# Layer 3's last conv with its third relation scored from weights made in layer 1, and one softmax over all three relations

## The chip, the cores and the metric

One core of a Trainium2 chip runs the whole program. Its engines are TensorE (PE, matmuls), VectorE (DVE), ScalarE (ACT), GpSimd (POOL) and SyncE (SP, which here issues nearly all DMAs). The metric is the device time of one execution in microseconds (us), lower is better; three runs of the kernel before are shown.

## The reference

Four graph networks follow one another on 128 nodes with 768 features and 2048 edges; each adds its result to `x` and normalises. The change touches the second network (layer 1 in the kernel's count), where only memory and engine time are borrowed, and the last one (layer 3), two relational attention convs:

```python
def rgat_conv(x, W, q, k, b, src, dst, etype, heads, out_ch, n_nodes):
    xr = jnp.einsum('nd,rdf->rnf', x, W)          # three relations
    oi = xr[etype, dst]
    oj = xr[etype, src]
    qi = oi @ q
    kj = oj @ k
    alpha = jax.nn.leaky_relu(qi + kj, NEG_SLOPE)
    m = jax.ops.segment_max(alpha, dst, num_segments=n_nodes)
    e = jnp.exp(alpha - m[dst])
    z = jax.ops.segment_sum(e, dst, num_segments=n_nodes)
    a = e / (z[dst] + EPS)
    msg = (a[:, :, None] * oj.reshape(-1, heads, out_ch)).reshape(-1, heads * out_ch)
    return jax.ops.segment_sum(msg, dst, num_segments=n_nodes) + b

h = rgat_conv(x, W1, q1, k1, b1, ..., 4 heads of 192)
h = elu(h)
out = rgat_conv(h, W2, q2, k2, b2, ..., 1 head of 768)      # the last conv
x = layernorm(x + out)
```

## The kernel before

The kernel holds everything in on-chip memory and streams the weights. Every engine has one list of instructions written out by hand, and the engines wait for each other on named semaphores (`ev("name")`). DVE's `done` and `step` make DVE wait for its own instruction before it goes on.

**Weights.** SP loads the weights as chunks of 128 x 3 x 768 numbers (1152 KB) into eight `raw` slots, in one fixed order, and waits with each chunk until its slot is free (`used`). Other loads stand in the same list at fixed chunks: at layer 2's first chunk SP waits until all one-hots are made (`oh_made`) and issues six row loads (`load_arow`) into `G`.

**Split products.** A chunk in `SPLIT` is split into a high part (ACT, `hi`, a copy in a shorter format) and a low part (DVE, `lo`, the difference). PE multiplies a half chunk in nine matmuls of 384 columns (`split_half`). Four slots hold the parts, so `hi` waits until PE has finished the half chunk four places earlier in the list. Chunks outside the list are multiplied in full precision (`dense`), where each matmul appears as two instructions.

**Layer 1's edge tiles.** For each of 16 tiles of 128 edges PE gathers node values by one-hot matrices (`gather`, 8 matmuls), ACT scales them, applies relu and makes a high part (`r_hi`), DVE makes the low part (`r_lo`), and PE adds both into the target nodes (`scatter`, 4 matmuls). PE's order is gather t, scatter t - 2. DVE makes the last one-hots behind tiles 0 and 1. `G` holds the edges' indices until then and lies idle until layer 2's rows come.

**Layer 3's first conv** scores four heads by transposing each relation's product and multiplying it with q and k (`xr_scores`); `scores3(r)` on DVE copies the dots, waits until PE has spread them over the columns (`spread_r`), and adds. Filler matmuls (`keep_busy`) stand on PE where it waits for the softmax.

**Layer 3's last conv.** PE makes relation 0 in the banks `HP` and relation 1 in `SB` from split chunks, then relation 2 in `HP` in full precision. ACT copies each product into `G[:, r, :]`. DVE multiplies it with the q and k rows in `G[:, 4:6, :]` and sums (a dot of 768 columns each), PE spreads k's dot (`spread2`), DVE makes the scores and their lowest, ACT the exponentials, DVE weights them by edge counts, PE turns them (`turn2`) and sums with `G` (`sum2`). Relations 0 and 1 go through this while relation 2 is multiplied. Relation 2 goes through a second round when its product is there, and the two softmaxes are joined by a rescaling factor (`rescale`, `early_scale`). The two sums stand in `TP` (early) and `HP` (late), and DVE adds both to `X` (`residual`), followed by the layer norm and the store, half by half.

Of the kernel before, what the change touches and what calls it, by code (L numbers as in the profile page):

```python
# [43 lines left out]
def build(nc, io, out):  # L44
    ctx = ExitStack()
    with ctx:
# [69 lines left out]
        r = REL - 1  # L116
        SPLIT[-8:-8] = [(L3W[1, r, a], h) for h in range(2) for a in range(2)]
# [36 lines left out]
        run3 = sb("run3", [P, 8])  # L154
# [124 lines left out]
        RN = REL * P  # L279

# [100 lines left out]
        def _(sp):  # L381
# [30 lines left out]
            for n in range(N):  # L412
# [75 lines left out]
        def _(pe):  # L488
# [616 lines left out]
            for r in range(REL - 1):  # L1105
                for a in range(2):
                    product_chunk((HP, SB)[r], 2, r, a)
            def spread2(r0, r1, bank, n):

                pe.wait_ge(ev("qk_out"), n)  # L1110
                for r in range(r0, r1):
                    last = pe.matmul(bank[:, (r - r0) * P:(r - r0 + 1) * P], qkn[:, 9, r:r + 1].broadcast_to((P, P)), ident[:, :],
                                     start=True, stop=True)
                last.then_inc(ev("spread2"), 1)

            def turn2(r0, r1, bank, n):
                pe.wait_ge(ev("weights2"), n)
                for r in range(r0, r1):
                    last = pe.transpose(bank[:, (r - r0) * P:(r - r0 + 1) * P], weight3(H3)[:, r * P:(r + 1) * P], ident[:, :])
                last.then_inc(ev("turned2"), 1)  # L1120

            def sum2(r0, r1, pair, h, n):
                pe.wait_ge(ev("turned2_out"), n)
                for r in range(r0, r1):
                    last = pe.matmul(pair[:, h, 0:HALF], weight3_T(H3)[:, r * P:(r + 1) * P], half(G[:, r, :], h),
                                     start=r == r0, stop=r == r1 - 1)
                last.then_inc(ev("early_sum" if r0 == 0 else "summed_h"), 1)
# [12 lines left out]
            keep_busy(5, SB[:, 1, :])  # L1140
            turn2(2, 3, SB[:, 1, :], 2)
            keep_busy(2, AC[:, 1, :])
            pe.wait_ge(ev("xr_out"), REL + 5)
            for h in range(2):
                sum2(2, 3, HP, h, 2)

        @block.scalar
        def _(act):
# [405 lines left out]
            for a in range(2):  # L1554
                for h in range(2):
                    hi(L3W[2, 1, a], h)
            for r in range(REL):
                if r < REL - 1:
                    act.wait_ge(used, L3W[2, r, 1] + 1)
                    act.activation(cols(G[:, r, :]), two((HP, SB)[r % 2]), ACT.Copy).then_inc(ev("xr_out"), 1)  # L1560
                    continue

                act.wait_ge(ev("lowest2"), 1)
                act.activation(weight3(H3)[:, 0:2 * P], score3(H3)[:, 0:2 * P], ACT.Exp, bias=run3[:, 0:1], scale=-1.0)\
                   .then_inc(ev("exped2"), 1)
                act.wait_ge(ev("xr_half"), 1)
                act.activation(half(G[:, r, :], 0), HP[:, 0, 0:HALF], ACT.Copy).then_inc(ev("xr_out"), 1)
            act.wait_ge(ev("turned2"), 1)
            act.activation(weight3_T(H3)[:, 0:2 * P], AC[:, 1, 0:2 * P], ACT.Copy).then_inc(ev("turned2_out"), 1)

            act.wait_ge(ev("qk_out"), 5)
            act.activation(half(G[:, REL - 1, :], 1), HP[:, 1, 0:HALF], ACT.Copy).then_inc(ev("xr_out"), 1)
            act.wait_ge(ev("lowest2"), 2)
            act.activation(weight3(H3)[:, 2 * P:RN], score3(H3)[:, 2 * P:RN], ACT.Exp, bias=run3[:, 3:4], scale=-1.0)\
               .then_inc(ev("exped2"), 1)
# [6 lines left out]
        def _(dve):  # L1582
# [128 lines left out]
            def residual(f, inv):  # L1711
                for h in range(2):
                    dve.wait_ge(ev("summed_h"), 2 * f + h + 1)
                    step(dve.scalar_tensor_tensor(half(X[:, :], h), HP[:, h, 0:HALF], inv, half(X[:, :], h), ALU.mult, ALU.add))
                    stats_half(h, X[:, :])
# [457 lines left out]
```

## Time and profile before

| | us |
|---|---|
| median of 3 runs | 429.12 (429.02 to 430.28) |
| the profiled execution | 429.99 |
| its span, first to last instruction | 428.2 |
| PE busy in the span | 409.8 |
| DVE busy | 290.8 |
| ACT busy | 204.2 |
| mean granted TensorE clock | 0.995 |

The profiled execution is one of its own, so its time differs a little from the median; the span leaves out what lies before the first and after the last instruction. Times in the rows are us from the start of the span. PE's busy time counts matmuls whose ends are modelled, so a full PE is not one at its peak rate.

### The profile page before, as it was taken

The page shows a single profiled execution, that of the slowest core. Times are in us where ns is not written, and L with a number is a line of the kernel's source. Part 1 is how long each engine was busy: PE and PEld are TensorE (multiplying, and loading weights), DVE is VectorE, ACT ScalarE, POOL GpSimd, SP SyncE. Part 2 cuts the span into 40 slices and gives each one's busy share as a digit, 9 for nine tenths or more (in the row PEclk, how much of TensorE's full clock was granted, in tenths as well). Part 3 has the DMA queues.
Part 4 walks back from the last instruction along what each step waited for, and adds up shares of the span by engine and source line. Part 5 has one row for each costly group of instructions (what it writes and reads, how often), then busy time and mean ns, then how long its engine had stood idle before and what let it go on. Part 6 is the DMA issues. An engine that isn't in the chain of part 4 may idle for free.

```text
span 428.2 us, 6075 instructions
## 1 busy us (share of the span) xinstructions
PE 409.8 (96%) x2244; PEld 340.9 (80%) x2244; DVE 290.8 (68%) x584; ACT 204.2 (48%) x313; POOL 7.6 (2%) x19
## 2 busy tenths in 40 slices
PE   6899998999999999999999999999999999999993
PEld 3476868888988866887899999996456989999962
DVE  4854777898899578876584452152688867757765
ACT  2155376677676424654268862101125646555411
POOL 4000000000000000000000000000000000000000
PEclk9999999999999999999999999999999999999997
DMA  8999999999998607999974004494999948600001
GB/s 285 385 400 400 401 402 401 384 402 397 402 403 319 223 2 305 368 402 368 402 273 144 1 2 148 148 323 162 296 329 322 386 183 300 216 2 0 2 1 37
DMA packets 41621, 110.53 MB, mean 258 GB/s; under 512 B 4356, under 2 KB 4977, under 8 KB 41336
## 3 DMA queue, kind: packets, MB, share of 16 engines
q1 hardware_dynamic: 41160, 110.12, 69.3%
q8 instruction: 18, 0.29, 0.3%
q10 hardware_dynamic: 432, 0.02, 0.1%
q14 instruction: 11, 0.09, 0.1%
HBM read 109.74 MB, written 0.39 MB: 257 GB/s over the span
## 4 chain that ended last, share of the span: by engine, by line
PE 60%; issue 19%; DMA 9%; DVE 5%; SPq 3%; ACT 2%; POOL 0%; POOLq 0%; DVEq 0%; ACTq 0%
PE AC L528 7%; PE HP L528 6%; PE AC L512 6%; PE HP L512 5%; PE AC L817 5%; DMA raw<-L_gnn_W_dram 3%; DMA G<-L_gnn_a_dst_dram 3%; PE SB L555 3%; DMA Hs<-L_gnn_agg_b_dram 3%; PE AC L907 2%; PE HP L937 2%; PE SB L955 2%; PE TP L937 2%; PE TP L623 2%; PE TP L898 2%
## 5 line engine op out<-in xcount | busy, mean ns | idle before, releaser
L1597 DVE TENSOR_TENSOR parts<-raw,parts 128x1152 fp32r<-128x1152 f32 (+1 forms) x70 | 89.2, 1309 | 17.2 <-ACT parts L1162 16.5
L1162 ACT ACTIVATE parts<-raw 128x1152 fp32r<-128x1152 f32 (+1 forms) x70 | 76.5, 1123 | 18.4 <-DMA raw<-L_gnn_W_dram 11.7
L528 PE MATMUL HP<-parts 128*128 128x384 f32 x306 | 58.1, 343 | 1.0 <-DVE parts L1597 0.7
L528 PEld LDWEIGHTS HP<-parts 128*128 128x128 f32 x306 | 52.7, 188 | 3.7 <-DVE parts L1597 1.5
L528 PE MATMUL AC<-parts 128*128 128x384 f32 x228 | 43.1, 341 | 0.9 <-DVE parts L1665 0.6
L512 PE MATMUL AC<-raw,elT 128*128 128x384 f32 x128 | 43.3, 486 | 0.0
L512 PE MATMUL HP<-raw,xT 128*128 128x384 f32 (+1 forms) x108 | 41.8, 534 | 0.3 <-ACT xT L1151 0.3
L528 PEld LDWEIGHTS AC<-parts 128*128 128x128 f32 x228 | 39.2, 188 | 2.3 <-DVE parts L1665 0.8
L512 PEld LDWEIGHTS AC<-raw,elT 128*128 128x128 f32 x128 | 23.4, 190 | 14.2 <-issue 0.5
L512 PEld LDWEIGHTS HP<-raw,xT 128*128 128x128 f32 x108 | 19.7, 190 | 16.2 <-issue 9.1
L1625 DVE CUSTOM_DVE_ANT_0 tmp<-Hs,G 128x768 f32<-128x768 f32 (+1 forms) x24 | 20.8, 867 | 13.3 <-ACT Hs L1200 6.5
L1946 DVE TENSOR_TENSOR parts<-tmp,parts 128x768 fp32r<-128x768 f32 x16 | 15.3, 955 | 15.6 <-ACT parts L1423 14.5
L817 PE MATMUL AC<-raw,lay 128*128 128x384 f32 x72 | 24.0, 486 | 0.0
L555 PEld LDWEIGHTS SB<-ident,ones 128*128 128x128 f32 x176 | 21.1, 192 | 1.1
L555 PE MATMUL SB<-ident,ones 128*128 128x128 f32 x176 | 21.4, 275 | 0.0
L817 PEld LDWEIGHTS AC<-raw,lay 128*128 128x128 f32 x72 | 13.5, 190 | 8.2
L1200 ACT ACTIVATE Hs<-HP 128x768 f32<-128x768 f32 (+1 forms) x12 | 8.8, 733 | 20.2 <-PE HP L512 12.9
L1897 DVE TENSOR_TENSOR parts<-raw,parts 128x1152 fp32r<-128x1152 f32 x12 | 15.9, 1353 | 2.0 <-ACT parts L1371 2.0
L623 PEld LDWEIGHTS TP<-att,Hs 128*128 128x128 f32 x128 | 15.7, 191 | 1.0 <-ACT att L1181 0.7
L623 PE MATMUL TP<-att,Hs 128*128 128x128 f32 x128 | 16.3, 275 | 0.0
L1239 ACT ACTIVATE tmp<-tmp 128x768 f32<-128x768 f32 (+1 forms) x12 | 9.3, 773 | 14.0 <-DVE tmp L1661 9.7
L1171 ACT ACTIVATE att<-att,red 128x128 f32<-128x128 f32 x14 | 5.6, 398 | 19.9 <-DVE red L1633 19.9
(283 smaller groups left out, 666.4 us busy)
## 6 DMA issues: line engine op xcount, KB each, us to landing
raw<-L_gnn_W_dram SPq DMA_DIRECT2D x42, 1152.0 KB, 15.0
raw<-L_gnn_W_type_dram SPq DMA_DIRECT2D x12, 1152.0 KB, 11.4
raw<-L_gnn_W_dram SPq DMA_DIRECT2D x16, 768.0 KB, 5.8
raw<-L_gnn_msg_W_dram SPq DMA_DIRECT2D x6, 1152.0 KB, 16.6
raw<-L_gnn_agg_W_dram SPq DMA_DIRECT2D x4, 1152.0 KB, 11.5
G<-L_gnn_a_src_dram SPq DMA_DIRECT2D x10, 384.0 KB, 12.7
G<-L_gnn_a_dst_dram SPq DMA_DIRECT2D x10, 384.0 KB, 13.6
raw<-L_gnn_W_dram SPq DMA_DIRECT2D x6, 384.0 KB, 6.8
```

What stands on the lines that cost most here:

```text
L512: last = pe.matmul(o, left(kt), w[:, j, a:b], start=start and j == 0, stop=stop and j == k - 1)
L528: return pe.matmul(o, x[:, kt * P:(kt + 1) * P], w[:, j, :], start=start and first, stop=stop and final)
L555: pe.matmul(bank[:, 0:P], ones[:, :], ident[:, :], start=True, stop=True)
L623: last = pe.matmul(block_of(TP, k), hbuf(g)[:, k * P:(k + 1) * P], wtT, start=True, stop=True)
L817: last = pe.matmul(o, x[:, c:c + P], half(w[:, j, :], h), start=False, stop=stop and j == 2)
L937: last = pe.matmul(block_of(pair, c), w_of(n)[:, kt % 3, c * P:(c + 1) * P], right[:, kt * P:(kt + 1) * P], start=kt == 0, stop=kt == KT - 1)
L1162: act.activation(hi_of(k), half_of(k), ACT.Copy).then_inc(ev("hi_made"), 1)
L1239: act.activation(tmp[:, 1, 0:c], tmp[:, 1, 0:c], ACT.Exp).then_inc(ev("elu_exp"), 1)
L1597: dve.tensor_tensor(lo_of(k), half_of(k), hi_of(k).bitcast(F32), ALU.subtract).then_inc(ev("lo_made"), 1)
L1625: ins = dve.tensor_tensor_reduce(junk[:, 0:c], hbuf(g), arow(g)[j], 1.0, 0.0, ALU.mult, ALU.add, dot_of(g, j))
L1897: dve.tensor_tensor(type_slot(k, 1), half_3(w_of(L1T[t, a]), h), type_slot(k, 0).bitcast(F32), ALU.subtract)\
L1946: dve.tensor_tensor(el[:, 2 * (t % 2) + 1, :], tmp[:, t % 2, :], el[:, 2 * (t % 2), :].bitcast(F32), ALU.subtract)\
```

## The change

- The third relation's q and k dots of the last conv are no longer made from its product. `x W q` is `x (W q)`: DVE makes the 768 x 2 numbers `wqk` from relation 2's weights and the q and k rows in layer 1 (`turned_weights`, twelve dots of 768 columns), and PE multiplies them with the transposed input at the start of the last conv (twelve instructions of 2 columns).
- For that, SP loads both chunks of relation 2 into `G` and the q and k rows into two `bias` slots, at the second out_W chunk, behind the wait for the one-hots. Layer 2's six rows move from layer 2's first chunk to its third and wait for the twelve dots. Five of the dots stand behind edge tiles 5, 7, 9, 11 and 13, the other seven behind the low parts of out_W.
- Relation 1's last four half chunks are ordered by half, and its dots are made half by half. One low part moves from the last conv into `scores3(2)` of the first one.
- Relation 2's scores come first, then relation 0's, then relation 1's; one lowest, one exponential over 384 columns, one weighting, one turn and one sum over all three relations into `TP`. The second round, the rescaling and the fillers of the last conv go.

```diff
@@ SPLIT
         r = REL - 1
+        SPLIT[-4:] = [(L3W[2, 1, a], h) for h in range(2) for a in range(2)]
...
+        WQ_TILES = (5, 7, 9, 11, 13)
@@ SP
-                if n == L2W1[0, 0]:
+                if n == L1D["out_W", 1]:
                     sp.wait_ge(ev("oh_made"), ET)
+                    for a in range(2):
+                        sp.dma_start(G[:, 3 * a:3 * a + 3, :], chunks[L3W[2, REL - 1, a]]).then_inc(ev("ld_wqk"), 16)
+                    sp.wait_ge(ev("x_biased"), 1)
+                    sp.dma_start(bias[:, 0, :], bc(io["L3_gnn_q2"].rearrange("d a -> (d a)"))).then_inc(ev("ld_wqk"), 16)
+                    sp.wait_ge(ev("ew_dot"), 1)
+                    sp.dma_start(bias[:, 5, :], bc(io["L3_gnn_k2"].rearrange("d a -> (d a)"))).then_inc(ev("ld_wqk"), 16)
+                if n == L2W1[1, 0]:
+                    sp.wait_ge(ev("wqk"), 2 * KT)
                     for g in (G2, G2 + 1, G2 + 2):
                         load_arow(g)
@@ PE, last conv
+            product_chunk(HP, 2, 0, 0)
+            pe.wait_ge(ev("wqk"), 2 * KT)
+            for k in range(KT):
+                if k % 3 == 0:
+                    xt_ready(4, k // 3)
+                last = pe.matmul(AC[:, 0, 0:2], left_x(k), wqk[:, k, :], start=k == 0, stop=k == KT - 1)
+            last.then_inc(ev("qk_dot"), 1)
+            product_chunk(HP, 2, 0, 1)
+            spread2(2, AC[:, 1, :], 1)
+            for h in range(2):
                 for a in range(2):
-                    product_chunk((HP, SB)[r], 2, r, a)
+                    split_half(SB[:, h, 0:HALF], L3W[2, 1, a], h, a == 0, a == 1)
+            spread2(0, AC[:, 0, :], 2)
             pe.wait_ge(ev("xr_out"), REL + 2)
-            xt_ready(4, 0)
-            dense(halves(HP), left_x, L3W[2, 2, 0], range(0, 3), True, False)
-            spread2(0, 2, AC[:, 0, :], 4)
-            xt_ready(4, 1)
-            dense(halves(HP), left_x, L3W[2, 2, 1], range(3, 6), False, True, None, "xr_half")
-            turn2(0, 2, AC[:, 1, :], 1)
-            keep_busy(2, SB[:, 1, :])
-            sum2(0, 2, TP, 0, 1)
-            spread2(2, 3, SB[:, 0, :], 5)
-            sum2(0, 2, TP, 1, 1)
-            keep_busy(5, SB[:, 1, :])
-            turn2(2, 3, SB[:, 1, :], 2)
-            keep_busy(2, AC[:, 1, :])
-            pe.wait_ge(ev("xr_out"), REL + 5)
-            for h in range(2):
-                sum2(2, 3, HP, h, 2)
+            last_product(0, 0)
+            last_product(0, 1, lambda: spread2(1, AC[:, 1, :], 3))
+            pe.wait_ge(ev("xr_out"), REL + 3)
+            last_product(1, 0)
+            last_product(1, 1, turn2)
+            for h in range(2):
+                sum2(h)
@@ PE, new functions (last_product multiplies one half of one chunk of relation 2 in full precision,
@@ with mid() behind the first of its three matmuls)
+            def turn2():
+                pe.wait_ge(ev("weights2"), 1)
+                for r in range(REL):
+                    last = pe.transpose(SB[:, 0, r * P:(r + 1) * P], weight3(H3)[:, r * P:(r + 1) * P], ident[:, :])
+                last.then_inc(ev("turned2"), 1)
+            def sum2(h):
+                pe.wait_ge(ev("turned2_out"), 1)
+                for r in range(REL):
+                    if r == REL - 1:
+                        pe.wait_ge(ev("xr_out"), REL + 5 + h)
+                    last = pe.matmul(TP[:, h, 0:HALF], weight3_T(H3)[:, r * P:(r + 1) * P], half(G[:, r, :], h),
+                                     start=r == 0, stop=r == REL - 1)
+                last.then_inc(ev("summed_h"), 1)
@@ ACT, last conv
+            for h in range(2):
+                for a in range(2):
+                    if h and a:
+                        act.wait_ge(used, L3W[2, 0, 1] + 1)
+                        act.activation(cols(G[:, 0, :]), two(HP), ACT.Copy).then_inc(ev("xr_out"), 1)
                     hi(L3W[2, 1, a], h)
...
+                act.activation(half(G[:, 1, :], h), SB[:, h, 0:HALF], ACT.Copy).then_inc(ev("xr_out"), 1)
+            act.wait_ge(ev("lowest2"), 1)
+            act.activation(weight3(H3), score3(H3), ACT.Exp, bias=run3[:, 3:4], scale=-1.0).then_inc(ev("exped2"), 1)
+            act.wait_ge(ev("xr_half"), 1)
+            act.activation(half(G[:, 2, :], 0), HP[:, 0, 0:HALF], ACT.Copy).then_inc(ev("xr_out"), 1)
             act.wait_ge(ev("turned2"), 1)
+            act.activation(weight3_T(H3), SB[:, 0, 0:RN], ACT.Copy).then_inc(ev("turned2_out"), 1)
+            act.wait_ge(used, L3W[2, 2, 1] + 1)
+            act.activation(half(G[:, 2, :], 1), HP[:, 1, 0:HALF], ACT.Copy).then_inc(ev("xr_out"), 1)
@@ DVE, first conv, scores3(r)
                 done(dve.tensor_copy(qkn[:, 0:8, r], AC[:, 0, 8 * r:8 * r + 8]), "qk_out")
+                if r == REL - 1:
+                    lo(L3W[2, 0, 1], 0)
                 dve.wait_ge(ev("spread3"), r + 1)
@@ DVE, layer 1
+            def turned_weights(i):
+                dve.wait_ge(ev("ld_wqk"), 64)
+                k, j = i // 2, i % 2
+                dve.tensor_tensor_reduce(junk, G[:, k, :], bias[:, 5 * j, :], 1.0, 0.0, ALU.mult, ALU.add, wqk[:, k, j:j + 1])\
+                   .then_inc(ev("wqk"), 1)
+                dve.wait_ge(ev("wqk"), i + 1)
             for t in range(ET):
                 dve.wait_ge(ev("r_hi"), t + 1)
...
                 if t < 2:
                     edge_onehots(8 + 4 * t)
+                if t in WQ_TILES:
+                    turned_weights(WQ_TILES.index(t))
...
                     lo(L1D["out_W", a], h)
+            for i in range(len(WQ_TILES), 2 * KT):
+                turned_weights(i)
@@ DVE, last conv
+            lo(L3W[2, 0, 1], 1)
             for a in range(2):
+                lo(L3W[2, 1, a], 0)
...
+            dve.wait_ge(ev("qk_dot"), REL + 1)
+            done(dve.tensor_copy(qkn[:, 8:10, 2], AC[:, 0, 0:2]), "qk_out")
+            lo(L3W[2, 1, 0], 1)
+            scores2(2, AC[:, 1, :], 1)
+            lo(L3W[2, 1, 1], 1)
             dve.wait_ge(ev("ld_qk2"), 32)
+            dve.wait_ge(ev("xr_out"), REL + 2)
+            for j in range(2):
+                ins = dve.tensor_tensor_reduce(junk3, G[:, 0, :], G[:, 4 + j, :], 1.0, 0.0, ALU.mult, ALU.add, qkn[:, 8 + j, 0:1])
...
+            for h in range(2):
+                if h == 0:
+                    dve.wait_ge(ev("xr_out"), REL + 3)
+                else:
+                    scores2(0, AC[:, 0, :], 2)
+                    dve.wait_ge(used, L3W[2, 1, 1] + 1)
                 for j in range(2):
+                    step(dve.tensor_tensor_reduce(half(junk3, h), SB[:, 1, 0:HALF] if h else half(G[:, 1, :], h), half(G[:, 4 + j, :], h),
+                                                  1.0, 0.0, ALU.mult, ALU.add, alph[:, 0, 2 * h + j:2 * h + j + 1]))
+            done(dve.tensor_tensor(qkn[:, 8:10, 1], alph[:, 0, 0:2], alph[:, 0, 2:4], ALU.add), "qk_out")
+            scores2(1, AC[:, 1, :], 3)
+            done(dve.tensor_reduce(lowest, run3[:, 0:REL], mybir.AxisListType.X, ALU.min), "lowest2")
+            dve.wait_ge(ev("exped2"), 1)
+            done(dve.tensor_tensor_reduce(weight3(H3), weight3(H3), cnt3[:, :, :].rearrange("p r n -> p (r n)"), 1.0, 0.0,
+                                          ALU.mult, ALU.add, total), "weights2")
             step(dve.tensor_scalar(total, total, TINY, None, ALU.add))
+            step(dve.reciprocal(total, total))
+            residual(2, total)
             norm_x(4, last=True)
```

## Rows read from the trace of the kernel before

**Rows 1.** Windows, layer 1's edge tiles: busy per engine, clock, DMA share, GB/s.
```profile
230.00:235.00 5.00, 5.00 (x30) 5.00 (x29) 2.15 (x3) 4.08 (x5) 0.00 (x0) 1.00 0.09 31
```

**Rows 2.** Timeline of PE, edge tiles: start, length, line, what [idle before].
```profile
230.67 0.85 PE L907 MATMUL AC<-parts 128*128 128x384 f32 x4
...
232.75 0.85 PE L907 MATMUL AC<-parts 128*128 128x384 f32 x4
```

**Rows 3.** Timeline of DVE, low part of tile 5.
```profile
228.53 0.96 DVE L1946 TENSOR_TENSOR parts<-tmp,parts 128x768 fp32r<-128x768 f32 x1 [1.13 <-ACT parts L1423]
```

**Rows 4.** Timeline of PE, layer 3 (first conv's dots, then the last conv).
```profile
363.59 1.40 PE L1024 MATMUL AC<-qk,G 128*128 128x8 f32 x12
...
393.43 6.53 PE L528 MATMUL HP<-parts 128*128 128x384 f32 x36
...
406.04 4.03 PE L512 MATMUL HP<-raw,xT 128*128 128x384 f32 x12
409.91 0.61 PE L1112 MATMUL AC<-ident,qkn 128*128 128x128 f32 x4
...
415.08 1.56 PE L1125 MATMUL TP<-G,elT 128*128 128x384 f32 x4
...
419.83 1.53 PE L1125 MATMUL HP<-G,elT 128*128 128x384 f32 x4
```

**Rows 5.** Timeline of DVE, the last conv.
```profile
402.54 0.95 DVE L2075 CUSTOM_DVE_ANT_0 tmp<-G 128x768 f32<-128x768 f32 x1
...
403.53 0.96 DVE L2075 CUSTOM_DVE_ANT_0 tmp<-G 128x768 f32<-128x768 f32 x1
...
413.48 0.56 DVE L2106 CUSTOM_DVE_ANT_0 tmp<-G 128x384 f32<-128x384 f32 x1 [0.38 <-DVE run L2093]
...
416.97 0.29 DVE L2085 SCALAR_TENSOR_TENSOR Hs<-SB,qkn 128x128 f32<-128x128 f32 x1 [0.93 <-PE SB L1112]
...
422.29 0.60 DVE L1714 SCALAR_TENSOR_TENSOR X<-HP,run,X 128x384 f32<-128x384 f32 x1
```

**Rows 6.** Timeline of SP's DMA issues, layer 2's first and last early rows.
```profile
223.32 0.34 SPq L405 DMA_DIRECT2D G<-L_gnn_a_src_dram  x1
...
225.68 0.76 SPq L406 DMA_DIRECT2D G<-L_gnn_a_dst_dram  x1
```

**Rows 7.** 1024 KB row loads, a 768 KB chunk (257.9), layer 2's last rows: landings.
```profile
162.34 0.42 SPq L434 DMA_DIRECT2D G<-dst_dram  x1
DMA to landing us min/median/max: 4.7/5.7/6.8
...
DMA to landing us min/median/max: 4.4/4.4/4.4
...
DMA to landing us min/median/max: 5.3/6.2/7.1
```

**Rows 8.** The first long PE wait and windows (clock behind POOL's column) there and after.
```profile
18.87 0.29 PE L733 MATMUL SB<-ident,Hs 76*128 76x76 f32 x1 [1.34 <-DMA Hs<-L_gnn_agg_b_dram]
...
18.00:20.00 2.00, 1.13 (x6) 0.86 (x7) 1.73 (x7) 0.23 (x1) 0.00 (x0) 1.00 1.03 401
...
423.50:424.00 0.50, 0.00 (x0) 0.00 (x0) 0.36 (x2) 0.00 (x0) 0.00 (x0) 0.78 0.00 0
424.00:424.50 0.50, 0.00 (x0) 0.00 (x0) 0.00 (x0) 0.00 (x0) 0.50 (x1) 0.50 0.00 0
```

**Rows 9.** Timeline of DVE, layer 1 behind the low parts of out_W.
```profile
274.34 0.56 DVE L1962 TENSOR_TENSOR lay<-TP,lay 128x384 f32<-128x384 f32 x1 [14.63 <-PE TP L937]
```

**Rows 10.** Costliest group of the page, then timelines of PE and DVE, first conv.
```profile
L1597 DVE TENSOR_TENSOR parts<-raw,parts 128x1152 fp32r<-128x1152 f32 (+1 forms) x70 | 89.2, 1309 | 17.2 <-ACT parts L1162 16.5
...
379.98 4.18 PE L555 MATMUL TP<-ident,ones 128*128 128x128 f32 x36
...
380.25 0.69 DVE L1748 SCALAR_TENSOR_TENSOR Hs<-AC,qkn 128x512 f32<-128x512 f32 x1 [1.32 <-PE AC L1037]
...
383.06 0.56 DVE L1760 CUSTOM_DVE_ANT_0 elT<-elT,cnt 128x384 f32<-128x384 f32 x1 [0.19 <-ACT elT L1500]
```

More of the change, by code:

```diff
@@ L153, in build @@
         low3 = sb("low3", [P, H3])
-        run3 = sb("run3", [P, 8])
+        run3 = sb("run3", [P, 6])
+        wqk = sb("wqk", [P, KT, 2])
         inv3 = sb("inv3", [P, H3 + 1])
@@ L1116, in turn2 @@
[L1116 to L1127, printed above, removed]
@@ L1140, in _, with spread2 @@
-            keep_busy(5, SB[:, 1, :])
-            turn2(2, 3, SB[:, 1, :], 2)
-            keep_busy(2, AC[:, 1, :])
-            pe.wait_ge(ev("xr_out"), REL + 5)
+            def spread2(r, bank, n):
+                pe.wait_ge(ev("qk_out"), REL + n)
+                if n == REL:
+                    pe.wait_ge(ev("scored2"), 1)
+                pe.matmul(bank[:, 0:P], qkn[:, 9, r:r + 1].broadcast_to((P, P)), ident[:, :], start=True, stop=True)\
+                  .then_inc(ev("spread2"), 1)
@@ new lines, in last_product @@
+            def last_product(h, a, mid=None):
+                n = L3W[2, REL - 1, a]
+                if h == 0:
+                    wait_chunk(n)
+                for j in range(3):
+                    if j == 1 and mid:
+                        mid()
+                    last = pe.matmul(HP[:, h, 0:HALF], left_x(3 * a + j), half(w_of(n)[:, j, :], h),
+                                     start=a == 0 and j == 0, stop=a == 1 and j == 2)
+                if h:
+                    last.then_inc(used, 1)
+                elif a:
+                    last.then_inc(ev("xr_half"), 1)
@@ L1568, in _ @@
-            act.wait_ge(ev("turned2"), 1)
[L1569 to L1575, printed above, removed]
@@ L1713, in residual @@
                     dve.wait_ge(ev("summed_h"), 2 * f + h + 1)
[L1714 removed]
+                    step(dve.scalar_tensor_tensor(half(X[:, :], h), TP[:, h, 0:HALF], inv, half(X[:, :], h), ALU.mult, ALU.add))
                     stats_half(h, X[:, :])
@@ L2080, in _ @@
-            low, total, late, lowest, late_total, scale, inv, early_scale = (run3[:, i:i + 1] for i in range(8))
-            def scores2(n, r0, r1, bank, low):
-                dve.wait_ge(ev("spread2"), n)
-                s = score3(H3)[:, r0 * P:r1 * P]
-                step(dve.scalar_tensor_tensor(s.rearrange("p (r n) -> p r n", n=P), bank[:, 0:(r1 - r0) * P].rearrange("p (r n) -> p r n", n=P),
-                                              -1.0, qkn[:, 8, r0:r1].unsqueeze(2).broadcast_to((P, r1 - r0, P)), ALU.mult, ALU.subtract))
-                step(dve.scalar_tensor_tensor(s, s, SLOPE, s, ALU.mult, ALU.min))
-                return dve.tensor_tensor_reduce(s, s, far3[:, r0:r1, :].rearrange("p r n -> p (r n)"), 1.0, 3e38, ALU.add, ALU.min, low)
@@ new lines, in _, with scores2 @@
+            lowest, total = run3[:, 3:4], run3[:, 4:5]
+            def scores2(r, bank, n):
+                dve.wait_ge(ev("spread2"), n)
+                s = score3(H3)[:, r * P:(r + 1) * P]
+                done(dve.tensor_scalar(s, bank[:, 0:P], -1.0, qkn[:, 8, r:r + 1], ALU.mult, ALU.subtract), "scored2")
+                step(dve.scalar_tensor_tensor(s, s, SLOPE, s, ALU.mult, ALU.min))
+                step(dve.tensor_tensor_reduce(s, s, far3[:, r, :], 1.0, 3e38, ALU.add, ALU.min, run3[:, r:r + 1]))
@@ L2108, in _ @@
-            done(dve.tensor_tensor(qkn[:, 8:10, r], alph[:, 0, 0:2], alph[:, 0, 2:4], ALU.add), "qk_out")
-            step(scores2(2, 2, 3, SB[:, 0, :], late))
-            done(dve.tensor_tensor(lowest, low, late, ALU.min), "lowest2")
-            weights2(2, 2, 3, late_total)
-            dve.wait_ge(ev("rescale"), 1)
-            step(dve.scalar_tensor_tensor(total, total, scale, late_total, ALU.mult, ALU.add))
-            step(dve.tensor_scalar(total, total, TINY, None, ALU.add))
-            step(dve.reciprocal(inv, total))
@@ L2117, in _ @@
-            step(dve.tensor_tensor(early_scale, scale, inv, ALU.mult))
-            for h in range(2):
-                dve.wait_ge(ev("early_sum"), h + 1)
-                step(dve.scalar_tensor_tensor(half(X[:, :], h), TP[:, h, 0:HALF], early_scale, half(X[:, :], h), ALU.mult, ALU.add))
-            residual(2, inv)
+                    step(dve.tensor_tensor_reduce(half(junk3, h), SB[:, 1, 0:HALF] if h else half(G[:, 1, :], h), half(G[:, 4 + j, :], h),
+                                                  1.0, 0.0, ALU.mult, ALU.add, alph[:, 0, 2 * h + j:2 * h + j + 1]))
```

54 lines of the change are left out of this document (8 added, 46 removed).

## The prediction

> **What bounds the kernel now.** I read the windows first, then the timelines of PE, DVE, ACT and SP in three places that the diff touches: layer 1's edge tiles, the end of layer 3's first conv, and its last conv.
>
> In layer 1's edge tiles PE is busy for all 5.00 us of the window that I show, and DVE for 2.15 [rows 1]. A tile is one gather and one scatter on PE: scatter 5 starts at 230.67 and scatter 6 at 232.75, with gather 8 between them, so a tile takes 2.08 us [rows 2]. What is lost by PE here is lost for good: all that follows in the layer hangs on the last scatter. DVE's part is the low half of a tile, 0.96 us, and ahead of it DVE waited 1.13 us for ACT [rows 3].
>
> In the last conv PE is again the engine that is nearly full: 36 matmuls of relation 0, 36 of relation 1, 12 instructions for relation 2 twice, and the sums at the end, with nine filler matmuls between them where it waits for the softmax of the third relation. The end is on DVE: the second half's residual starts at 422.29 and its statistics and the norm follow it [rows 4, 5].
>
> **The change, part by part.**
>
> *Layer 1, loads.* SP has issued both out_W chunks by then and sends layer 2's first rows at 223.32, when the one-hots are made [rows 6]. The change puts the one-hot wait ahead of that chunk and then issues four other loads: two chunks of 1152 KB and two rows spread over all partitions, 384 KB each, 3072 KB or 3.146 MB in all. DVE waits for all four (64 counts) right behind tile 5's low part, which ends at 228.53 + 0.96 = 229.5 [rows 3]. When have they landed? From an idle queue, 1024 KB landed 4.7 us after issue, and the next 1024 KB, issued at 162.34, after 6.8 us [rows 7]; 1.049 MB at the full 401 GB/s [rows 8] is 2.6 us, which leaves 2.1 us of start and end. So 2.1 + 3.146/0.401 = 9.95 us after 223.35, and 0.2 for the slower start that the 768 KB chunk shows (4.4 us, of which 2.0 are bytes) [rows 7]: **233.5 us**, 4 us after DVE began to wait.
>
> The Trainium skill, "DMA: Bandwidth & Descriptors", section "Anatomy of one DMA — SWDGE (gpsimd) path", fits a DMA as 2.0 us plus bytes over 436 GB/s; it is stated for another issuing path. By it the four would land after 9.2 us, at 232.6, as an estimate, and the sum below would be 0.9 lower; for the second of the two 1024 KB loads it gives 168.8 and the trace has 169.1.
>
> *What is queued behind the wait.* Behind tile 5's wait on DVE stand the first product of weights and q (0.99 us from start to start, the price of a 768-wide dot [rows 5]) and tile 6's low part. Scatter 6 needs that, and PE wants it at 232.75 [rows 2]. It comes at landing + 0.05 + 0.99 + 0.96 + 0.05. PE therefore stalls for landing − 230.7, that is **2.8 us**. Behind the stall the loop runs on at its old pace: tile 7's low part and each further dot (behind tiles 7, 9, 11, 13) fit, since two tiles give DVE 4.16 us and ask 2 × 0.96 + 0.99 = 2.9. No slack later gives the 2.8 back. Bounds: if only bytes counted, landing is 231.2 and the stall 0.5. If the two spread rows are as slow as layer 2's were (six of 256 KB issued from 223.32 on, the last landed 7.1 us after its issue at 225.68, 9.5 us for 1.57 MB [rows 6, 7], 166 GB/s), they need 4.7 us instead of 2.0: 236.2, stall 5.5. I take 2.8, by the rows whose sizes are nearest.
>
> *TensorE's clock.* At the end of the kernel PE's last matmuls start at 419.83 and last 1.53 us, to 421.36 [rows 4]; the granted clock is 1.00 (2.4 GHz) up to 423.5 and falls within the next half microsecond, to 0.50 (1.2 GHz) [rows 8]. That is 2.1 to 2.6 us after the last matmul, and the stall above is as long. Between the start and the end no PE wait is above 1.34 us, and there the clock stayed [rows 8]. So the stall can end at 1.2 GHz. No row shows matmuls at that level or how long it holds. If it held as long as the clock took to fall (2.4 us, an estimate from these rows), a full PE does half the work in it: **1.2 us** lost. Bounds 0 (it doesn't fall) and 2.4 (it holds for twice that).
>
> The Trainium skill, "TensorE: Matmul & The Clock Gate", section "Part 1: The HAM clock gate (the "warmup" mystery)", says that the throttled level is the default and that activity releases it, which speaks against any new idle stretch on PE; by this rule the case with a fall is the one to expect, and the rows above agree that idling leads there.
>
> *Layer 1, the other seven dots and layer 2's rows.* Seven dots run after the low parts of out_W, 6.9 us, in the 14.63 us in which DVE waits for product 2 [rows 9]: nothing. Without that cover they would cost 6.9. The six row loads for layer 2, 3.1 us of SP's issuing [rows 6], move behind them, into layer 1's chain of products, ahead of layer 2's second pair of chunks; nothing there reads them before the norm: nothing. The second out_W chunk, now behind four loads, lands 2.9 us after them, near 236.5, while the edge tiles still run: nothing.
>
> *First conv, one low part moved forward.* DVE now makes it between its copy of q and k and the scores at 380.25, where it waits 1.32 us for PE; the op takes 1.31 on the mean of 70 and some waits, so the scores begin up to 0.15 late. PE's 36 filler instructions run from 379.98 to 384.0 (4.18 with the last one's end), and the first weights are there at 383.06 + 0.56 + 0.08 = 383.7 [rows 10], so most is covered: **0.1** (0 to 0.15).
>
> *Last conv.* Removed from PE: nine fillers, two separate softmax rounds, the early sum with its own residual on DVE. Added: six two-column dots on the wqk weights. I add up PE's new order from 393.43: 72 split matmuls as before, to 406.04, so 12.6; the dots at a 12-instruction row of the first conv, 1.4; three spreads of two and a turn of three at 4.18/36 = 0.116 [rows 10], 1.05; third relation, 24 instructions at (409.91 − 406.04)/12 = 0.3225, 7.75; sums, 12 instructions at 0.34 (between that and 1.56/4 [rows 4]), 4.1. That is 26.9.
>
> Who could hold PE up in this? DVE's dots of relation 0 follow the last low part (about 404.6) and take 2.0 [rows 5]; half dots 2 × 0.6, scores of three ops 1.0 [rows 5], the other half dots 1.2, the add 0.2: relation 1's q and k stand at 410.4. PE wants them near 410.3, after the first third of the third relation's second chunk: 0.2 of stall. Then scores (1.0), lowest, exp over 384 columns and weights end near 413.7, and PE comes to the turn at 414.6; ACT's copy of the turned weights ends near 415.7, the product at 416.2. So 27.1, the end at 420.5, and the second residual at 420.6 instead of 422.29: **−1.7**. Bounds: −2.2 (dots at half of their row, no stall) and −1.2 (PE waits 0.7 more).
>
> **Sum.** +2.8 + 1.2 + 0.1 − 1.7 = **+2.4 us** on the profiled execution's 429.99 (span 428.2 and 1.8 around it). That execution is 0.9 above the median of the runs, 429.12; the difference goes onto the median: **431.5**.
>
> **Rivals.**
> 1. *The clock stays up.* +1.2, 430.3. For it: the idle stretch is hardly longer than what the clock stood at the end. Against it: the end of the kernel, where a stretch as short already brought the fall.
> 2. *The spread rows are slow.* Landing past 235, stall 4.5 to 5.5, clock down: +4.1 to +5.1, 433.2 to 434.2. For it: layer 2's rows in the same place; against: the 1024 KB rows ran at full rate.
> 3. *Faster.* The loads land by 231.2: stall 0.5 or less, no clock, and −1.7 to −2.2 in the end remain: −1.1 to −1.7, 427.4 to 428.0. It decides below a landing of 231.0, 7.7 us after issue; against it, no load from an idle queue landed without 2 us of its own.
> 4. *The end gains nothing*, because DVE has relation 1's dots 1.7 us later than I add up: PE stands at the second spread and the whole end shifts; 433.2. Against it: DVE's ops all have rows.
>
> **How the numbers follow.** Forecast with the clock falling 0.43, own range 430.6 to 432.7; rival 1 0.32 (429.4 to 431.3); rival 2 0.12; rival 3 with landings before 232.2 0.08; rival 4 0.05. The range of 8 in 10 leaves out rival 3 and the upper half of rivals 2 and 4: 429.4 to 433.8. A change within 0.3% (1.29 us: 427.83 to 430.41), about what this measurement can tell from none: over half of rival 1 (0.19), most of rival 3 (0.05) and the low edge of the forecast (0.03), 0.27. Faster by more: 0.06, from rival 3 and the ends of rival 1. Slower by more: 0.67.
>
> **What would show it.** Right: in layer 1's edge tiles a DVE wait of about 4 us on the weight loads into G, behind tile 5; one PE pause of 2 to 3.5 us before scatter 6, then 2.08 us a tile (or slower for a few); granted clock under 1.00 just after; the last conv shorter by 1.7 from its transposes to the second residual, with PE pauses of a few tenths only. Wrong: no pause at scatter 6, a pause far over 4, or a last conv that isn't shorter.

## Result, and the profile after

The changed kernel takes 433.68 us (median of 4 runs, 433.23 to 434.81), the kernel before on the same chip 429.07 us (429.02 to 430.28): a ratio of **1.0095, interval 1.0061 to 1.0128**. It is slower by 4.6 us, where 2.4 were forecast.

The profiled execution of the changed kernel took 433.31 us with a span of 431.5, 3.3 above the 428.2 of before. That execution of before lay 0.9 above its median and this one lies 0.4 below its own; 3.3 + 0.9 + 0.4 is the 4.6 of the medians.

First the page of the changed kernel: the span, and in its table of costliest groups the scatters of the edge tiles with the idle time ahead of them (the last pair: idle us, and what ended it).

```profile
span 431.5 us, 6088 instructions
...
L919 PE MATMUL AC<-parts 128*128 128x384 f32 x64 | 14.7, 352 | 4.0 <-DVE parts L1986 4.0
```

PE waits 4.0 us in front of its 64 scatter matmuls, for DVE's low parts. The rest follows that wait backwards: to DVE, to the loads, and forward to the clock.

The timeline of SP's issues: the four new loads, then the second out_W chunk.

```profile
223.06 0.90 SPq L450 DMA_DIRECT2D G<-L_gnn_W_dram  x2
224.01 0.48 SPq L452 DMA_DIRECT2D bias<-L_gnn_q_dram  x1
224.53 0.67 SPq L454 DMA_DIRECT2D bias<-L_gnn_k_dram  x1
225.25 0.45 SPq L394 DMA_DIRECT2D raw<-L_gnn_out_W_dram  x1
```

Landings of the same loads, from issue: first the two chunks into `G`, then the two rows into `bias`.

```profile
DMA to landing us min/median/max: 5.4/6.7/8.0
...
DMA to landing us min/median/max: 8.7/8.9/9.1
```

The k row is there at 224.53 + 9.1 = 233.6. The timeline of DVE shows who waits for it:

```profile
228.23 0.96 DVE L1986 TENSOR_TENSOR parts<-tmp,parts 128x768 fp32r<-128x768 f32 x1 [1.12 <-ACT parts L1457]
233.69 0.96 DVE L1978 CUSTOM_DVE_ANT_0 tmp<-G,bias 128x768 f32<-128x768 f32 x1 [4.51 <-DMA bias<-L_gnn_k_dram]
...
234.70 1.83 DVE L1986 TENSOR_TENSOR parts<-tmp,parts 128x768 fp32r<-128x768 f32 x2
...
252.41 0.96 DVE L1986 TENSOR_TENSOR parts<-tmp,parts 128x768 fp32r<-128x768 f32 x1 [0.67 <-DVE wqk L1978]
```

Tile 5's low part ends at 229.2; then 4.51 us of nothing, one dot, and the low parts of tiles 6 and 7 back to back, both late. The last line is tile 14's low part, which stands behind the dot that follows tile 13 and begins 0.67 us after it. The timeline of PE, from scatter 5 on (L919 is a scatter, L910 a gather):

```profile
230.38 0.85 PE L919 MATMUL AC<-parts 128*128 128x384 f32 x4
231.07 1.55 PE L910 MATMUL SB<-parts 128*128 128x384 f32 x8
235.80 0.95 PE L919 MATMUL AC<-parts 128*128 128x384 f32 x4 [3.17 <-DVE parts L1986]
236.59 2.45 PE L910 MATMUL TP<-parts 128*128 128x384 f32 x8
238.83 1.49 PE L919 MATMUL AC<-parts 128*128 128x384 f32 x4
240.11 1.70 PE L910 MATMUL HP<-parts 128*128 128x384 f32 x8
241.65 0.85 PE L919 MATMUL AC<-parts 128*128 128x384 f32 x4
...
252.05 0.86 PE L919 MATMUL AC<-parts 128*128 128x384 f32 x4
253.52 0.94 PE L919 MATMUL AC<-parts 128*128 128x384 f32 x4 [0.61 <-DVE parts L1986]
...
255.91 0.96 PE L919 MATMUL AC<-parts 128*128 128x384 f32 x4
```

This answers to [rows 2]: scatter 6 comes at 235.80 instead of 232.48 (230.38 + 2.08). A gather, which took 1.55 before the pause, takes 2.45 behind it, and the two tiles from scatter 6 to scatter 8 take 5.85 instead of 4.16. The windows of that stretch, with the granted clock behind POOL's column, say why:

```profile
236.00:237.00 1.00, 1.00 (x7) 1.00 (x7) 1.00 (x2) 0.81 (x2) 0.00 (x0) 0.98 0.07 28
237.00:238.00 1.00, 1.00 (x5) 1.00 (x4) 0.62 (x3) 0.69 (x1) 0.00 (x0) 0.50 0.02 9
...
240.00:241.00 1.00, 1.00 (x6) 1.00 (x6) 0.00 (x0) 0.59 (x1) 0.00 (x0) 0.82 0.00 0
241.00:242.00 1.00, 1.00 (x8) 1.00 (x7) 0.71 (x1) 0.41 (x2) 0.00 (x0) 1.00 0.00 0
```

PE is busy for the whole of each microsecond but gets 1.2 GHz (0.50) from about 237.0 to 240.4. The last conv, in the timelines of PE (transposes; dots on `wqk`; the spread of relation 1; the sums) ...

```profile
397.45 1.18 PE L582 MATMUL TP<-ident,tmp 128*128 128x128 f32 x6 [0.24 <-DVE tmp L2106]
...
401.81 1.40 PE L1163 MATMUL AC<-wqk,xT 128*128 128x2 f32 x12
...
415.73 0.49 PE L1124 MATMUL AC<-ident,qkn 128*128 128x128 f32 x2
...
421.54 4.03 PE L1138 MATMUL TP<-G,elT 128*128 128x384 f32 x12
```

... and of DVE (q and k of relation 1; the second residual, which answers to the last line of [rows 5]):

```profile
415.51 0.16 DVE L2148 TENSOR_TENSOR qkn<-alph 128x2 f32<-128x2 f32 x1
...
425.61 0.62 DVE L1744 SCALAR_TENSOR_TENSOR X<-TP,run,X 128x384 f32<-128x384 f32 x1 [0.64 <-PE TP L1138]
```

The rows of before that these are set against, from its timeline of PE (L907 is the scatter there: 8, 13, 14 and the last, 15; then the transposes):

```profile
236.91 0.85 PE L907 MATMUL AC<-parts 128*128 128x384 f32 x4
...
247.31 0.86 PE L907 MATMUL AC<-parts 128*128 128x384 f32 x4
248.35 0.93 PE L907 MATMUL AC<-parts 128*128 128x384 f32 x4 [0.18 <-DVE parts L1946]
...
250.75 0.97 PE L907 MATMUL AC<-parts 128*128 128x384 f32 x4
...
392.30 1.18 PE L570 MATMUL TP<-ident,tmp 128*128 128x128 f32 x6 [0.24 <-DVE tmp L2062]
```

Put together, after against before, in us of the two profiled executions:

| stretch | before | after | difference |
| --- | --- | --- | --- |
| first new load issued (row load in [rows 6]) | 223.32 | 223.06 | -0.3 |
| scatter 6, as shifted by that | 232.48 | 235.80 | +3.3 |
| scatter 6 to scatter 8 | 4.16 | 5.85 | +1.7 |
| scatter 13 to scatter 14 | 1.04 | 1.47 | +0.4 |
| last scatter to the last conv's transposes | 141.55 | 141.54 | 0.0 |
| transposes to the second residual | 29.99 | 28.16 | -1.8 |

The sum is +3.3, the difference of the spans. No part of the diff runs ahead of the first line, so its 0.3 is put down to the execution.

### The profile page after: what moved, and what is told of

Same layout as the page of the kernel before. It is cut to its first block, busy times and chain, and to the rows that moved or that the text cites. A ratio compares the mean times of both kernels' runs of the same rounds, so it can differ in the third digit from the quotient of the medians.

```text
span 431.5 us, 6088 instructions
## 1 busy us (share of the span) xinstructions
PE 411.0 (95%) x2238; PEld 341.9 (79%) x2238; DVE 299.2 (69%) x603; ACT 203.8 (47%) x311; POOL 7.6 (2%) x19
## 4 chain that ended last, share of the span: by engine, by line
PE 60%; issue 19%; DMA 10%; DVE 6%; ACT 2%; SPq 2%; POOL 0%; POOLq 0%; DVEq 0%; ACTq 0%
PE AC L540 7%; PE HP L540 6%; PE AC L524 6%; PE HP L524 5%; PE AC L829 5%; DMA raw<-L_gnn_W_dram 4%; DMA G<-L_gnn_a_dst_dram 3%; PE SB L567 3%; PE HP L516 2%; DMA bias<-L_gnn_k_dram 2%; PE HP L949 2%; PE SB L967 2%; PE TP L949 2%; PE TP L635 2%; PE AC L919 2%
## 5 line engine op out<-in xcount | busy, mean ns | idle before, releaser
L540 PE MATMUL AC<-parts 128*128 128x384 f32 x228 | 43.1, 341 | 0.9 <-DVE parts L1695 0.6
L524 PE MATMUL HP<-raw,xT 128*128 128x512 f32 (+1 forms) x84 | 33.7, 548 | 0.3 <-ACT xT L1185 0.3
L524 PEld LDWEIGHTS HP<-raw,xT 128*128 128x128 f32 x84 | 15.3, 190 | 13.5 <-issue 9.1
L567 PEld LDWEIGHTS SB<-ident,ones 128*128 128x128 f32 x162 | 19.3, 192 | 0.8
L567 PE MATMUL SB<-ident,ones 128*128 128x128 f32 x162 | 19.5, 275 | 0.0
L919 PE MATMUL AC<-parts 128*128 128x384 f32 x64 | 14.7, 352 | 4.0 <-DVE parts L1986 4.0
## 6 DMA issues: line engine op xcount, KB each, us to landing
raw<-L_gnn_agg_W_dram SPq DMA_DIRECT2D x4, 1152.0 KB, 11.6
```

The lines of the kernel that those rows point to most:

```text
L524: last = pe.matmul(o, left(kt), w[:, j, a:b], start=start and j == 0, stop=stop and j == k - 1)
L540: return pe.matmul(o, x[:, kt * P:(kt + 1) * P], w[:, j, :], start=start and first, stop=stop and final)
L567: pe.matmul(bank[:, 0:P], ones[:, :], ident[:, :], start=True, stop=True)
L919: last = pe.matmul(AC[:, h, 0:HALF], ohe[:, s, :], half(el[:, 2 * (s % 2) + m, :], h), start=s == 0 and m == 0, stop=s == ET - 1 and m == 1)
```

## The experiments

**Theory 1** is the prediction's: DVE's wait for four loads, placed behind tile 5, holds up tile 6's low part; PE pauses, and the clock falls behind the pause. The last conv is faster by 1.8 and loses none of it. **Theory 2**: the loss comes with the work as such, 3.1 MB more of traffic while the tiles run and twelve more dots on DVE, wherever the wait stands. **Theory 3**, on the clock: the slow tiles behind the pause are slow because their parts are late, not because PE had idled.

Ten kernels ran. Each edit is against the changed kernel unless another is named; each ratio is to the kernel before on the same chip.

**No dots in the tiles.** All twelve stand behind the low parts of out_W; loads and last conv stay.

```diff
-        WQ_TILES = (5, 7, 9, 11, 13)
+        WQ_TILES = ()
```

> All twelve dots of weights with q and k run behind the low parts of out_W, none in the edge tiles; the four loads stay where the change put them. If DVE's wait for the loads behind tile 5 is the whole loss (theory 1), no PE pause and no clock fall are left in the tiles, the time falls by the 3.2 us pause, the 1.7 us of half clock and the 0.4 us at tile 14, and the last conv's gain of 1.8 us stays: 427.0 to 427.8 us. If the 3.1 MB of extra loads during the tiles or the twelve dots themselves cost the time (theory 2), wherever the dots stand, it stays at 433 or falls by less than 1 us.

428.00 us against 430.01: **0.9962 (0.9936 to 0.9987)**, 0.2 above the expected range. The timeline of PE has scatter 5 and scatter 6 one tile apart again:

```profile
232.13 0.85 PE L919 MATMUL AC<-parts 128*128 128x384 f32 x4
...
234.21 0.85 PE L919 MATMUL AC<-parts 128*128 128x384 f32 x4
```

In front of scatter 14 PE waits 0.18, as before the change. The loads are all still there, so the loss is in the place of the wait, and the last conv's gain comes out as a shorter time.

**The first dot one tile later and one earlier**: `WQ_TILES = (6, 7, 9, 11, 13)` and `WQ_TILES = (4, 7, 9, 11, 13)`.

> The first dot, and with it the wait for the loads, stands one tile later (behind 6 instead of 5); the others stay behind 7, 9, 11 and 13. Theory 1: the pause shrinks by one tile, 2.08 us, to about 1.1 us, too short for the clock to fall; 433.7 - 2.1 - 1.7 = about 429.9, between 428.5 and 430.3. Theory 2: no change, 433 to 434.5.

> The first dot stands one tile earlier (behind 4 instead of 5), the others as in the change. Theory 1: the pause grows by 2.08 us to about 5.3 us, the clock falls as before: 435.2 to 436.3 us, and a little more if half of the clock lasts longer. Theory 2: no change, 433 to 434.5.

One tile later: 429.70 us, **1.0022 (0.9993 to 1.0052)**; one earlier: 436.70, **1.0166 (1.0144 to 1.0187)**, both against the 430.01 above. The first lies in its range, the second 0.4 above it. The timeline of PE, first with the dot behind tile 6 ...

```profile
236.39 0.99 PE L919 MATMUL AC<-parts 128*128 128x384 f32 x4 [1.92 <-DVE parts L1986]
```

... then with it behind tile 4:

```profile
236.28 1.62 PE L919 MATMUL AC<-parts 128*128 128x384 f32 x4 [5.94 <-DVE parts L1986]
```

Landing stays and the product that is wanted moves by a tile, so the pause moves with it: 5.94, 3.17 and 1.92 us for tiles 4, 5 and 6, none without a dot. The steps are not the 2.08 of a tile because the landings differ from execution to execution: the 1.92 where 1.1 was expected goes with a k row that landed at 234.3, 0.7 later than in the change. The trace with the dot behind tile 6 is of the slowest of its ten executions: 433.41 us, with a mean granted clock of 0.988 and the clock at 0.50 in two stretches, from 237.1 and from about 254.2. Six of the ten have 0.996 or 0.997 and 428.6 to 429.7 us, which fits a shorter pause without a fall, as expected, but no trace shows one of these. Behind the 5.94 the clock stayed low up to about 241, so that the tile behind it was slow as well.

**Fillers in the pause.** PE multiplies into a bank that is free while it waits for tile 6's low part.

```diff
+                if t == 8:
+                    pe.wait_ge(ev("relu_out"), 7)
+                    keep_busy(13, TP[:, 0, :])
```

> The changed kernel with 13 filler matmuls (2.9 us) on PE between gather 8 and scatter 6, in which it else pauses; they write a bank that the next gather overwrites. Theory 1 with the clock as its second part: the pause stays as it is (scatter 6 comes at the same time), the clock doesn't fall, and 1.7 us come back: about 432.0, granted clock 1.00 throughout the tiles. If the slow stretch behind the pause is not the clock's but comes from ACT and DVE being out of step, the time stays at 433 to 434.5.

432.89 us against 430.01: **1.008 (1.0055 to 1.0105)**. The timeline of PE:

```profile
232.47 3.06 PE L567 MATMUL TP<-ident,ones 128*128 128x128 f32 x26
236.53 0.94 PE L919 MATMUL AC<-parts 128*128 128x384 f32 x4 [0.99 <-DVE parts L1989]
237.30 1.55 PE L910 MATMUL TP<-parts 128*128 128x384 f32 x8
238.69 0.85 PE L919 MATMUL AC<-parts 128*128 128x384 f32 x4
```

And one of its windows:

```profile
237.00:238.00 1.00, 1.00 (x8) 1.00 (x7) 1.00 (x2) 0.82 (x2) 0.00 (x0) 1.00 0.00 0
```

The time is 0.9 above the expected one: the k row landed 0.7 later here (DVE's first dot starts at 234.42), so scatter 6 is later than in the change, by 4.05 instead of 3.3. The times alone don't tell this kernel from the change, as the two intervals overlap; the traces do. The clock is 1.00 in every microsecond of the tiles, the gather takes 1.55 again and the next scatter follows after 2.16. By the terms, 4.05 + 0.43 instead of 3.3 + 1.7 + 0.4 is 0.9 less; the span is 430.7, 0.8 less. Theory 3 falls: the parts were later, and the tiles faster.

**The layer 1 part alone**, on the kernel before: the loads, the twelve dots and the moved rows, with the old last conv. No product reads `wqk` here. Once with the dots in the change's places, as in this diff, and once with `WQ_TILES = ()`.

```diff
+        WQ_TILES = (5, 7, 9, 11, 13)
...
+                if n == L1D["out_W", 1]:
+
+                    sp.wait_ge(ev("oh_made"), ET)
+                    for a in range(2):
+                        sp.dma_start(G[:, 3 * a:3 * a + 3, :], chunks[L3W[2, REL - 1, a]]).then_inc(ev("ld_wqk"), 16)
...
+                if t in WQ_TILES:
+                    turned_weights(WQ_TILES.index(t))
```

> The kernel before, with the change's layer 1 part alone: the four loads, the twelve dots at the change's places, layer 2's rows moved behind them. The last conv is that of before and the twelve numbers are not used (work is added, the result is the reference's). Theory 1: the pause, the clock's fall and the 0.4 us at tile 14 appear whole: 5.3 us above the kernel before (3.3 + 1.7 + 0.4), ratio 1.011 to 1.014. Theory 2 (the cost lies in how the layer 1 part and the new last conv meet, or in the last conv): under 2 us.

> The same as before_plus_layer1, with all twelve dots behind out_W's low parts instead of five in the edge tiles. Theory 1: loads, dots and moved rows cost nothing when nothing waits for the loads: the time of the kernel before, ratio 0.998 to 1.002. Theory 2 (3.1 MB more and 12 us of DVE cost): above 1.004.

435.84 us, **1.0138 (1.0101 to 1.0175)**, and 429.34, **1.0001 (0.9969 to 1.0034)**, both against 429.27. In the first the timeline of PE has the pause:

```profile
235.26 1.62 PE L918 MATMUL AC<-parts 128*128 128x384 f32 x4 [3.88 <-DVE parts L1965]
```

Loads, dots and moved rows cost nothing measurable where nobody waits (the interval is 1.3 us down and 1.5 up); five of the dots in the tiles cost 6.5 us of medians, 1.2 more than expected. Theory 2 falls. Part of the 1.2 is in this trace: PE was still waiting when the clock fell ...

```profile
234.00:235.00 1.00, 0.00 (x0) 0.00 (x0) 0.96 (x3) 0.00 (x0) 0.00 (x0) 0.50 0.47 187
```

... and the low level held up to about 240.8. Scatter 6 to scatter 8 took 6.81 us here, 2.65 more than at full clock, where the change lost 1.7.

**Dots behind tiles 9, 11 and 13**, the other nine behind out_W: `WQ_TILES = (9, 11, 13)`.

> The changed kernel with three dots in the edge tiles, behind 9, 11 and 13, when the loads have landed (234), the other nine behind out_W's low parts. Theory 1: no pause; dots in the tiles cost nothing but the 0.4 us that the trace shows at tile 14: 0.4 us above no_dots_in_tiles. If dots in the tiles cost by themselves, 1 us or more above it.

427.43 us against 429.27: **0.9955 (0.993 to 0.998)**. The timeline of PE at scatter 14:

```profile
247.75 0.94 PE L919 MATMUL AC<-parts 128*128 128x384 f32 x4 [0.24 <-DVE parts L1986]
```

There is no pause at scatter 6. Set against the layer 1 part without dots in the tiles, measured beside it (429.34), this kernel is 1.9 us faster; the two differ in the last conv and in three dots that cost no wait, so this agrees with the gain of 1.8 read from the traces. The 0.4 us that I expected at tile 14 from the dot behind tile 13 isn't there either, although that dot is.

**Wait for three loads.** The rows come right behind the first chunk; the second chunk gets a semaphore of its own, for which only the dots on its rows wait. The dots stay in the change's places.

```diff
-                    for a in range(2):
-                        sp.dma_start(G[:, 3 * a:3 * a + 3, :], chunks[L3W[2, REL - 1, a]]).then_inc(ev("ld_wqk"), 16)
+                    sp.dma_start(G[:, 0:3, :], chunks[L3W[2, REL - 1, 0]]).then_inc(ev("ld_wqk"), 16)
...
+                    sp.dma_start(G[:, 3:6, :], chunks[L3W[2, REL - 1, 1]]).then_inc(ev("ld_wqk2"), 16)
@@ turned_weights
-                dve.wait_ge(ev("ld_wqk"), 64)
+                dve.wait_ge(ev("ld_wqk"), 48)
+                if k >= 3:
+                    dve.wait_ge(ev("ld_wqk2"), 16)
```

> The changed kernel with its dots at its own places (5, 7, 9, 11, 13), but the loads in another order (first chunk, q row, k row, second chunk), and the five dots wait only for the first three, which is all that they read. The first chunk landed 5.4 us after its issue and a row takes about 1.0: landing near 230.6 instead of 233.7, so the pause shrinks from 3.2 to 0.2 us (0 to 1), the clock doesn't fall: within 1 us of no_dots_in_tiles, faster than the change by 4 to 5 us. If dots in the tiles or DVE's order are the cost, it stays at the change's time.

429.46 us against 429.27: **0.9985 (0.9961 to 1.0008)**. The timeline of DVE, first dot ...

```profile
231.40 0.96 DVE L1980 CUSTOM_DVE_ANT_0 tmp<-G,bias 128x768 f32<-128x768 f32 x1 [1.95 <-DMA bias<-L_gnn_k_dram]
```

... and of PE, scatter 6:

```profile
233.50 0.95 PE L919 MATMUL AC<-parts 128*128 128x384 f32 x4 [0.62 <-DVE parts L1988]
```

With 1152 KB less to wait for, the landing comes 2.2 us sooner, at 231.4 (230.6 was expected), the pause is 0.62, and the clock stays at 1.00 through the tiles. The same five dots stand in the same places, and 1.1% of the time is back.

**Late dots again, and the moved low part by itself.** Once more `WQ_TILES = (9, 11, 13)`, and beside it the same with relation 0's low part back from `scores3(2)` to the last conv.

```diff
-                if r == REL - 1:
-                    lo(L3W[2, 0, 1], 0)
...
-            lo(L3W[2, 0, 1], 1)
+            for h in range(2):
+                lo(L3W[2, 0, 1], h)
```

> The kernel of dots_at_9_11_13 again in more rounds: the version that the runs so far point to. 0.993 to 0.998 of the kernel before, 426.5 to 428.0 us, the last conv's gain of 1.8 us with nothing against it.

> The same kernel with one part of the change undone: the low part that the change makes ahead of the first conv's third scores goes back to the start of the last conv. Where it was moved to, the trace of the change shows scores 0.15 late and no time lost after them; where it came from, DVE has 2.4 us of waits between the low parts. If those cover it, both versions have the same time within 0.3 us. If the move is part of the last conv's gain, this one is 0.5 to 1.3 us slower.

428.31 us, **0.9977 (0.9951 to 1.0002)**, and 427.81, **0.997 (0.9953 to 0.9987)**, against 429.42. The first is 0.3 us above its expected range. Transposes to second residual take 28.17 us with the low part back and 28.16 without: moving it into `scores3(2)` is worth nothing in time, and the 0.5 us between the two medians, the one with the low part back being the lower, is within their intervals. The median with late dots lies 0.5% below the kernel before in the earlier run and 0.2% in this one, and both lie below the change. Three intervals of kernels without the wait (no dots in the tiles, late dots, low part back) stay under 1; the one that reaches 1.0002 leaves the size of the gain open.

## Why the prediction was right, and where its sizes were off

- **Direction and place: right.** A wait in DVE's queue behind tile 5, ended by the k row; tile 6's low part late; one pause on PE in front of scatter 6; the old pace once the clock was back. Three kinds of edit show it: moving the wait moves the pause, waiting for less shortens it, and the layer 1 part alone brings the loss without the new last conv.
- **The pause: 2.8 forecast, 3.3 measured.** Landing was worked out as 10.2 us after the first issue and took 10.6 (+0.4), and from landing to scatter 6 it took 2.17 instead of 2.05. This execution landed early: in eight of the ten traces with the same four loads the k row came 9.9 to 10.1 us after its own issue, here 9.1. There landing took 11.4 to 11.6 us from the first issue, 1.2 to 1.4 more than forecast. The spread rows landed about 1 us each behind the chunks (232.7 and 233.6 behind 231.5): rival 2, slow rows, fell. The Trainium skill, "DMA: Bandwidth & Descriptors", section "Anatomy of one DMA — SWDGE (gpsimd) path", gave 9.2 us from first issue to landing by its fit, as an estimate; the trace has 10.6, 1.4 more, and the measurement decides.
- **The clock: 1.2 forecast, 1.7 measured, the largest miss.** The step that failed in size is "if it held as long as the clock took to fall": it held about 3.4 us, and a full PE loses half of that, 1.7. That PE does half the work in it was right (two tiles in 5.85). Rival 1, the clock stays up, fell in the profiled execution; the other three runs have no trace, and their mean granted clocks, 0.988 to 0.992, also occur in runs of the kernel before. The reason given for the fall holds less well. The forecast read from the end of the kernel that the clock falls 2.1 to 2.6 us after the last matmul; here it fell 4.3 us after it, with PE back at work. And the same trace has a PE pause nearly as long, ahead of everything that the diff touches, in which the clock stayed at 1.00:

```profile
73.00:74.00 1.00, 0.00 (x0) 0.00 (x0) 1.00 (x3) 1.00 (x4) 0.00 (x0) 1.00 1.03 399
...
74.09 0.49 PE L618 MATMUL SB<-ident,alph 128*128 128x128 f32 x2 [2.50 <-DVE alph L1655]
```

  So a fall behind a pause of this length was one of two outcomes, as the chances of the forecast had it (0.43 to 0.32), and that it came in the profiled execution is in part luck. The Trainium skill, "TensorE: Matmul & The Clock Gate", section "Part 1: The HAM clock gate (the "warmup" mystery)", says that the throttled level is the default and that activity releases it. The pair of traces with and without fillers agrees: 1.00 with them, 0.50 without.
- **"No slack later gives the 2.8 back": right. "Each further dot fits": nearly.** In front of scatter 14 PE loses another 0.43, which was not in the sum: tile 14's low part is late, and PE has no gather to do between scatters 13 and 14. The dot ahead of it doesn't fill that time: it ends at 251.74 and ACT's high part at 251.95, and DVE begins at 252.41. What it waits for is open (below).
- **The first conv: 0.1 forecast, 0.0 measured**; the scores begin at 385.40, 5.15 behind the 380.25 of before, and the transposes are 5.15 behind too, so they are not late at all (the 0.15 in one expectation above is a misreading).
- **The last conv: −1.7 forecast, −1.8 measured.** Piece by piece: the dots took the 1.40 of their row, relation 1's q and k stood 18.2 us behind the start of the transposes (18.1 by the sum), and the final sums began 24.1 behind it (24.1) and took 4.03 (4.1). Rivals 3 and 4 fell with this and with the landing.
- **The sum.** +3.3 + 1.7 + 0.4 − 1.8 = 3.6, less the 0.3 of the start. Set onto the median of before, 429.1, the terms give 432.7; the median of the runs is 433.7. Two of the four runs, at 434.0 and 434.8, have a mean granted clock of 0.988 where the profiled one has 0.992, but they have no trace that shows where it was low. Of that last 1 us the place is therefore not shown. Two things seen in other traces would fit: the later landing, and a second stretch of half clock at the end of the edge tiles (below).
- **The number.** 433.7 lies 0.1 inside the upper end of the range, 433.8, two of the four runs lie above it, and the forecast's own case ended at 432.7. Rivals 2 and 4 would have given 433.2 to 434.2 by other causes. That the range holds the median is in part luck; what bears the forecast out is the trace, not the number.

## What to carry to other kernels

A wait that is put into an engine's list of instructions costs the time from the point where the list's next product is wanted to the landing, plus what must still run between them; it is not free because the engine has idle time. Put the consumer where the data has landed, or let it wait only for what it reads: here that alone turned 1.0% slower into 0.2 to 0.5% faster (later dots) or no change (three loads). And look at the granted clock behind a pause on a full PE: in the change the pause cost 3.3 us and the half clock behind it another 1.7. The length of a pause alone doesn't say whether that comes: 2.50 us left the clock at 1.00 and 3.17 us, later in the same trace, didn't.

## What the runs showed of the hardware

- **The clock fell at different distances from the last matmul before the pause**: about 2.6 us after it in the layer 1 part alone (231.4 to 234.0), 4.0 with the dot behind tile 4, 4.3 in the change, where PE had already been back at work for 1.2 us. The low level held 3.4 us in the change and some 6.8 with the dot behind tile 4. After the 1.92 us pause it fell too, at 237.1, in the slowest of ten executions; after 0.62 it didn't, nor in a pause of 2.50 us ahead of 74.09 in the change, nor in one of 2.95 ahead of 74.52 in the layer 1 part without dots in the tiles.
- **It also falls where PE is counted as full.** Without dots in the tiles, the last wait of PE ahead of these windows, at the end of the tiles, was the 0.18 in front of scatter 14, and still:

```profile
250.00:251.00 1.00, 1.00 (x7) 0.88 (x7) 0.00 (x0) 0.00 (x0) 0.00 (x0) 0.95 0.00 0
251.00:252.00 1.00, 1.00 (x6) 1.00 (x5) 0.56 (x1) 0.49 (x1) 0.00 (x0) 0.50 0.00 0
252.00:253.00 1.00, 1.00 (x6) 1.00 (x6) 0.00 (x0) 0.00 (x0) 0.00 (x0) 0.50 0.00 0
```

  Just before, PE runs twelve matmuls with an output of one row, 1.60 us in all. The same twelve stand in the traces of the kernel before and of the change, where the clock stays at 1.00 there, so they alone don't bring it; what does is open. Three traces show such a stretch (no dots in the tiles, dot behind tile 6, late dots again). Mean granted clocks of 0.987 to 0.993 go with longer times in the kernel before as well: 430.3 to 432.8 us in ten of 25 runs, against 428.5 to 430.0 in the 15 runs at 0.994 and above. Where those ten were low, no trace shows.
- **The same four loads landed 9.1 to 10.1 us after the last issue** in ten traces; from that, as an estimate, the pause of one kernel varies by up to 1 us.
- **Open:** with five dots in the tiles scatter 14 waits about 0.6 us, with three it waits 0.24, though the last dot stands behind tile 13 in both. In the trace with three, DVE begins tile 14's low part 0.08 us after ACT's high part is there; with five, 0.46 after it.
